# Two softmax sums inverted on GpSimd as a power of minus one, instead of on VectorE

### What does this kernel compute?

```python
energy = jnp.einsum('bqhad,bkhad->bahqk', qd, kd)          # a = 0, 1: two score maps per head
energy = jnp.where(causal, NEG, energy)
scores = jax.nn.softmax(energy / np.sqrt(D), axis=-1)
diff = scores[:, 0] - lam * scores[:, 1]
diff = jnp.where(causal, NEG, diff)
diff = jax.nn.softmax(diff, axis=-1)
att = jnp.einsum('bhqv,bvhd->bqhd', diff, v)
```

### What does the change do?

The inverses of both sums move from VectorE's `invert`, which is gone, to GpSimd's `scale`, where a `tensor_tensor` raises the sums to the power -1, with the exponents in a small tile that is set once. GpSimd waits for the second exponential before it, and for its own result behind it.

```diff
+            minus1 = sba("minus1", [P, 2])
...
+                pool.memset(minus1[:, :], -1.0)
...
                     pool.tensor_tensor(zlam[:, b:b + 1], zsum[:, b, 0:1], lam[:, bass.ds(h, 1)], ALU.mult).then_inc(s_zlam, 1)
+
+                    pool.wait_ge(s_exp, 4 + 2 * (8 * h + u) + 2)
+                    pool.tensor_tensor(zrec[:, b, :], zsum[:, b, :], minus1[:, :], ALU.pow).then_inc(s_zrec, 1)
                     pool.wait_ge(s_zlam, 8 * h + u + 1)
-
                     pool.wait_ge(s_zrec, 8 * h + u + 1)
                     pool.tensor_scalar(e1, e1, zlam[:, b:b + 1], zrec[:, b, 1:2], ALU.mult, ALU.mult).then_inc(s_scaled, 1)
...
-                def invert(h, u):
-                    b = u % UB
-
-                    dve.wait_ge(s_exp, 4 + 2 * (8 * h + u) + 2)
-                    dve.reciprocal(zrec[:, b, :], zsum[:, b, :]).then_inc(s_zrec, 1)
-
...
                         if u < 8:
-                            invert(h, u)
                             if v := unit_at(h, hh, u, 1, first, last):
                                 row_max(v[0], v[2], 1)
```

### What does the profiler show before the change?

One profiled execution on the slowest core, in us unless ns is written; L12 is line 12 of the kernel. 1 busy time (PEld: TensorE's weight loads), 2 busy tenths in 40 slices (PEclk: granted clock), 3 DMA queues, 4 the chain that ended last, 5 costly groups with the idle time before them and its releaser, 6 DMA issues.

```text
span 857.4 us, 14582 instructions
## 1 busy us (share of the span) xinstructions
PE 680.7 (79%) x4824; PEld 576.8 (67%) x4824; DVE 620.3 (72%) x1531; ACT 482.8 (56%) x1132; POOL 373.0 (44%) x602
## 2 busy tenths in 40 slices
PE   5029999991757999999999999999996508999992
PEld 4029999980435666766667766666775408999992
DVE  5505766746687999999999999999976725566553
ACT  2205645630256878888888887887862303555540
POOL 1431122133344666766667676666640261212211
PEclk9999999995887999999999999999997558999997
DMA  9756446973000000000000000000000024653304
GB/s 264 181 184 223 160 135 222 221 232 100 0 0 1 1 2 1 1 2 1 2 1 2 1 2 1 1 2 1 2 2 0 16 98 143 207 178 134 132 11 159
DMA packets 47661, 64.86 MB, mean 76 GB/s; under 512 B 4214, under 2 KB 41082, under 8 KB 47600
## 3 DMA queue, kind: packets, MB, share of 16 engines
q1 hardware_dynamic: 43760, 55.78, 21.7%
q0 software_dynamic: 3840, 8.32, 2.8%
HBM read 47.37 MB, written 18.91 MB: 77 GB/s over the span
## 4 chain that ended last, share of the span: by engine, by line
PE 54%; DVE 16%; ACT 11%; issue 9%; DMA 6%; POOL 3%; SPq 1%; POOLq 0%; DVEq 0%
PE ps L961 8%; ACT exps_ L693 8%; PE ps L922 6%; DVE nmax L1217 5%; PE ps L846 5%; PE ps L845 5%; PE ps L847 5%; PE ps L827 5%; PE ps L828 5%; PE ps L829 5%; PE ps L936 4%; DMA dispatched<-zeros 3%; DVE exps_ L1237 2%; POOL dispatched L484 2%; ACT weightsT L707 2%
## 5 line engine op out<-in xcount | busy, mean ns | idle before, releaser
L693 ACT ACTIVATE exps_<-ps,nmax 128x1024 f32<-128x1024 f32 (+7 forms) x256 | 191.1, 747 | 47.4 <-DVE nmax L1217 46.5
L1217 DVE TENSOR_REDUCE nmax<-ps 128x1 f32<-128x1024 f32 (+7 forms) x256 | 190.7, 745 | 33.0 <-PE ps L923 33.0
L554 POOL TENSOR_SCALAR exps_<-exps_,zlam,zrec 128x1024 f32<-128x1024 f32 (+7 forms) x128 | 120.7, 943 | 118.2 <-DVE zrec L1223 116.4
L922 PE MATMUL ps<-kst,qst 128*128 128x512 f32 (+3 forms) x384 | 130.8, 406 | 24.6 <-ACT exps_ L693 23.6
L961 PE MATMUL ps<-weightsT,vst 128*32 128x128 f32 x1152 | 150.1, 276 | 0.0
L504 POOL DMA_INDIRECT xpert_rows_by_assignment<-ysb,place x48 | 51.7, 1077 | 202.6 <-ACT ysb L629 187.4
L1131 DVE SCALAR_TENSOR_TENSOR hlo<-ps,hhi 128x320 fp32r<-128x320 f32 x128 | 63.0, 492 | 92.6 <-ACT hhi L621 92.6
L961 PEld LDWEIGHTS ps<-weightsT,vst 128*32 128x32 f32 x1152 | 115.7, 110 | 20.3 <-issue 11.1
L621 ACT ACTIVATE hhi<-ps 128x320 fp32r<-128x320 f32 x128 | 56.0, 438 | 121.3 <-PE ps L829 121.3
L845 PE MATMUL ps<-w2hi,hhi 128*128 128x256 f32 x384 | 107.7, 281 | 0.0
L846 PE MATMUL ps<-w2lo,hhi 128*128 128x256 f32 x384 | 106.5, 277 | 0.0
(11 more groups left out here) (137 smaller groups left out, 1236.3 us busy)
## 6 DMA issues: line engine op xcount, KB each, us to landing
w1raw<-in_L_ffn_w SPq DMA_DIRECT2D x16, 1024.0 KB, 5.3
w2raw<-in_L_ffn_w SPq DMA_DIRECT2D x16, 1024.0 KB, 8.4
dispatched<-zeros SPq DMA_DIRECT2D x2, 2570.0 KB, 23.9
dsp<-dispatched SPq DMA_DIRECT2D x16, 257.0 KB, 5.2
rows<-xpert_rows_by_assignment SPq DMA_DIRECT2D x16, 256.0 KB, 5.4
dsp<-dispatched SPq DMA_DIRECT2D x16, 128.5 KB, 5.2
xpert_rows_by_assignment<-zeros SPq DMA_DIRECT2D x1, 2048.0 KB, 9.8
x<-in_L_attn_x SPq DMA_DIRECT2D x2, 512.0 KB, 4.1
```

Source lines behind the costliest of these rows:

```text
L554: pool.tensor_scalar(e1, e1, zlam[:, b:b + 1], zrec[:, b, 1:2], ALU.mult, ALU.mult).then_inc(s_scaled, 1)
L693: act.activation(ex[u % UB][s][:, 0:n], score_region(u, s)[:, 0:n], ACT.Exp, bias=nmax[:, u % UB, s:s + 1], scale=1.0, accum_out=zsum[:, u ...
L922: pe.matmul(o[:, a:b], q, keys, start=True, stop=(b < n))
L1217: dve.tensor_reduce(nmax[:, u % UB, s:s + 1], score_region(u, s)[:, 0:n], AX_X, ALU.max, negate=True).then_inc(s_nm, 1)
```

### How long did it take before?

| what | value |
|---|---|
| time, median of three runs | 857.82 us (857.72 to 858.61) |
| the profiled execution's own time | 859.26 us |
| its span | 857.4 us |
| granted TensorE clock, mean | 0.933 of full speed |
| busy share of the span | TensorE 79%, VectorE 72%, ScalarE 56%, GpSimd 44% |
| busy in the 350 us from 330 to 680 us | TensorE 312.49, VectorE 309.64, ScalarE 261.90, GpSimd 209.74 us |

### Faster or slower?

The kernel now needs 0.82% more time.

With the change the kernel takes 865.04 us (median of four runs, 864.51 to 866.44) against 858.22 us for the kernel before in the same comparison: a ratio of 1.0082, 95% interval 1.0064 to 1.0099. It is slower by 6.8 us. The profiled execution took 865.24 us, with a span of 863.4 us and a mean granted clock of 0.937; the span is 6.0 us longer than that of before. The change touches no instruction of the expert stages, and the granted clock is no lower (0.937 against 0.933).

What follows compares the result with a forecast made beforehand. The prediction took a ring of engines, none alone, to bound the attention stage. Of at most 9 us of reciprocals leaving VectorE, 3 to 4 would reach the end with GpSimd costing nothing: 854.5 us, 3.3 less, range 849 to 875.

Steps and rivals of the forecast that it cites:

- GpSimd stays off the path: Attention stage: the power fits GpSimd's 0.92 us idle per unit, and a scaling ended 1.28 us before the subtraction using it.
- The scaling would start about when it does now: GpSimd's scaling: a power of 0.3 to 0.6 us, started after the second exponential, fits into 0.92 us of idle time.
- 3 to 4 us of the 9 us of reciprocals reach the end: VectorE's order: 128 reciprocals at 0.07 us free at most 9 us; waits for TensorE swallow all but 3 to 4.
- The strongest way to slower: GpSimd: a software power of 1.2 us exceeds idle time by 0.28 us per unit, about 890 us; slower had chance 0.33.
- the ring of engines: Attention stage: work passes TensorE, VectorE, ScalarE, then VectorE, TensorE and ScalarE for the differences; no engine bounds it alone.

### Why was the prediction wrong?

Predicted were 854.5 us, 849 to 875, with an even chance of a gain. Measured were 865.04 us, a loss of 6.8 us: the range held it, the direction was wrong.

**The main cause.** GpSimd's power takes 743 ns ahead of each scaling of the second map, and moves that scaling to where VectorE wants to subtract the two maps. A running scaling holds the two-input subtraction until it ends. The subtractions grew from 103.6 to 122.1 us, those of 512 columns from 790 to 1341 ns. When the two-input subtraction was replaced by a one-input maximum of the same width in both kernels (which leaves the second map out of the result), they took 852.15 us (changed) and 852.05 us (before): with nothing to hold, nothing is lost.

The Trainium skill states this as a rule (SBUF — State Buffer, section "SBUF: two separate sides"): GpSimd and VectorE share one pair of ports as an exclusive lock, and a VectorE operation in a two-port mode, or one with two SBUF inputs against a GpSimd instruction that reads SBUF, waits for the whole GpSimd instruction if that started first. The trace agrees for the scaling: a subtraction of 512 columns that started 0.30 us into one ended 0.54 us after the scaling's end, where the shortest subtractions of this width take 0.68 us in all.

**"GpSimd stays off the path": the step that failed.** The prediction measured GpSimd by its idle time (0.92 us a unit) and by the room between the end of a scaling and the subtraction that needs its result. In both it was right: VectorE waits 1.0 us in all for scalings. But one engine held another here without a semaphore, and the subtractions grew by 18.5 us. What had to be looked up is which VectorE operation would start while the moved scaling ran, and whether that one can be held. The trace of before had signs of it. Its subtractions of 256 columns averaged 560 ns, hardly less than the 580 ns of 384 columns. The larger sign stood on GpSimd's side, in its scalings (300 to 690 us, shapes kept apart):

```profile
L554 POOL TENSOR_SCALAR exps_<-exps_,zlam,zrec 128x256 f32<-128x256 f32 x14 | 19.6, 1397 | 1.5 <-POOL zlam L550 0.2
...
L554 POOL TENSOR_SCALAR exps_<-exps_,zlam,zrec 128x1024 f32<-128x1024 f32 x14 | 16.8, 1201 | 9.4 <-DVE zrec L1223 9.4
```

A scaling of 256 columns took longer than one of 1024; 13 of the 14 ran beside VectorE's subtraction of 896 columns, and there GpSimd was the one that came out longer.

**"The scaling would start about when it does now": wrong.** That rested on a power of 0.3 to 0.6 us. It took 743 ns, and another 0.18 us passed until the scaling saw it, so about 0.92 us in all. In the timelines the subtraction of 512 columns started 0.95 us after the scaling beside it in the kernel before, and 0.30 us after it in the changed one. The size was off because the nearest row, a small multiplication of 301 ns, is not a price for a power. A smaller size would not have saved the forecast: with a multiplication of 227 ns in its place (the inverse left out) the kernel took 856.98 us, ratio 0.9989 to the kernel before, and the subtractions of 128 columns took longer instead, 836 ns against 302.

**"3 to 4 us of the 9 us of reciprocals reach the end": not settled.** With the power on GpSimd in both, the kernel without the reciprocals was 4.7 us faster (865.04 against 869.70 us), but with both in place each scaling waited for the power and for VectorE's inverse too, so this is not the price of the reciprocals alone. With no subtraction to hold, power and missing reciprocals together made no difference, and VectorE's wait for TensorE before the row maxima grew by 10 us: there the saved time seems to have turned into idle time.

**The strongest way to slower was the wrong one.** The prediction named a power that exceeds GpSimd's idle time, from 0.92 us on. At 0.74 us GpSimd had not run out of time: in the changed kernel it was busy for 281.93 of the 350 us from 330 to 680 us, and VectorE waited for it for 1.0 us in all. The loss came from where its work lay. Adding the power while VectorE kept the reciprocal cost 12.0 us, for the same reason or in part by ways not taken apart here.

**The sum.** VectorE's subtractions grew by 18.5 us, its shifts by 1.8 us, and about 9 us of reciprocals left its order (128 times 0.07 us, an estimate from the trace of before). VectorE is busy for 11.5 us more, its idle time fell by 5.5 us, and the span grew by the remaining 6.0 us.

**What stays open.** Held time in the subtractions does not translate one to one into the total. Four small multiplications in place of the power gave 861.23 us, 4.3 us more than one of them, with less held time (subtractions 96.0 against 104.7 us). Holding each scaling back until the subtraction of the unit before had ended gave 867.09 us: the subtractions were freed and the shifts were held in their place (597 to 730 ns). How much each unit's hold costs the ring of engines was not measured.

### What carries over to other kernels?

When work moves to GpSimd, look not only at whether it has idle time, but at which VectorE operations will start while its long operations run. Here the two-input subtraction was held until the end of a scaling, and so was the shift, which reads one map and writes one, without any wait in the trace: a hold is seen only as a longer operation. A group whose mean does not grow with its width (1341 ns for 512 columns, 1213 for 1024) is the sign, and shapes kept apart show it at once. To test it, replace the suspected operation in both kernels by one that such a neighbour does not hold, here a maximum with one input and an output of one column, and see whether the difference remains.

### What did the runs show of the hardware?

- A power of 128x2 on GpSimd took 743 ns on average and 691 at least; a multiplication of the same shape in the same place 227 ns on average.
- The power itself did not hold VectorE: a subtraction that started 0.19 us into a power of 0.71 us took its own 1.08 us. The Trainium skill (SBUF — State Buffer, section "SBUF: two separate sides") has the pair of ports held for the whole GpSimd instruction; for this one, which reads only two columns, the measurement says otherwise.
- Which of the two is held cannot be read from recorded starts that lie close together. In the changed kernel subtractions of 128 columns that started 0.04 to 0.05 us after a scaling took 0.28 us, no longer than the shortest; subtractions of 256 columns that started 0.17 to 0.19 us after one took 1.07 to 1.08 us, against 0.43 at least.
- The shift, one SBUF input and an SBUF output, was held by a running scaling too, 1.41 us instead of 0.53 for 512 columns; the one-input maximum, with an output of one column, was not, 747 ns on average with and without the delay.
